# Two expert layers: unnormalised rows through the slots, a second LayerNorm behind them, and row writes without addition

### Which function is being tuned?

```
x = x + 0.5 * ffn(layernorm(x));  x = x + attention(layernorm(x));  x = x + 0.5 * ffn(layernorm(x))

ffn(xt):                                   # xt: 4096 tokens x 256, 8 experts, capacity C = 512
    probs = softmax(xt @ wg)               # wg: 256 x 8
    idx = argmax(probs);  mask = one_hot(idx)
    locations = cumsum(mask) - mask        # place of the token in its expert
    mask = mask * (locations < C)          # tokens over the capacity get nothing
    gate = sum(probs * mask)
    out[token] = gate * (xt[token] @ W[idx].T + b[idx])
```

### What does the change do?

In both expert layers:

- Each row of X gets four more columns, and the rows of X themselves are scattered into the slots, not normalised ones: a row carries token number, gate, reciprocal deviation and shift.
- ScalarE normalises (one activation a tile with scale and bias by partition) for the router, and again for each tile that comes back from the slots. VectorE's normalisation of the expert layers goes.
- In the logits the router becomes the stationary operand (padded to 32 columns) and the turned tokens the moving one, 512 at a time; the result is copied by ScalarE and transposed back by TensorE. The count of a round follows its logits directly, ahead of the next round's transposes.
- The expert stage works in 16 units of two tiles in place of eight of four; the ring of results keeps four units. The first expert's slots are loaded in two pieces.
- VectorE forms x + gate * y, and the indirect DMA writes the rows without adding.
- Layer 0 loads X over two queues and issues the load of rounds 2 and 3 and the fill of the slots inside the layer's own block.

```diff
-ROW = D + 2
+IDX, GATE, RSTD, SHIFT = D, D + 1, D + 2, D + 3
+ROW = D + 4
+HALF = 2
+HALVES = EXPERTS * BT // HALF
...
+def load_input(eng, m, io, r):
+
+    per = TILES // ROUNDS
+    eng.dma_start(m.X[:, r * per:(r + 1) * per, 0:D],
+                  io["x"][r * per * P:(r + 1) * per * P, :].rearrange("(i p) d -> p i d", p=P)).then_inc(m.x_in[r], 16)
...
+            load_input(act, m, io, 1)
...
+    def shift(self, dve, r):
+
+        at = slice(r * self.n, (r + 1) * self.n)
+        dve.wait_ge(self.rstd_done, r + 1)
+        self.nc.vector.scalar_tensor_tensor(out=self.m.X[:, at, SHIFT], in0=self.mean[:, at], scalar=-1.0,
+                                            in1=self.rstd[:, at], op0=ALU.mult, op1=ALU.mult)\
+            .then_inc(self.shift_done, 1)
...
+        lgt = st.enter_context(nc.psum_tensor(f"{tag}_lgt", [2 * COLS, BLOCK], F32))
+        lg = [st.enter_context(nc.psum_tensor(f"{tag}_lg{r}", [P, BT, 2, COLS], F32)) for r in range(2)]
+        xetp = [xtp[:, 0, u, :].rearrange("p (c t) -> p c t", c=KC) for u in range(2)]
+        yp = [xtp[:, 1, u, :] for u in range(2)]
...
+        LOADS = [(0, 1), (1, 1)] + [(2 * e, 2) for e in range(1, EXPERTS)]
...
+                for r in range(2, ROUNDS):
+                    load_input(sp, m, io, r)
+                fill_slots(sp, m, m.XS[0], m.filled[0])
...
+            per = HALF * P
+            for n, (u0, k) in enumerate(LOADS):
+                sp.dma_start(xe[:, u0:u0 + k, :, :].rearrange("p u t d -> p (u t) d"),
+                             xs[u0 * per:(u0 + k) * per, :].rearrange("(t p) d -> p t d", p=P)).then_inc(xe_in[n], 16)
...
-            def normalise(r):
-                dve.wait_ge(mo.rstd_done, r + 1)
-                for i in range(r * RT, (r + 1) * RT):
-                    mo.normalise(rows[:, i, 0:D], i).then_inc(xn_ready, 1)
...
             moments(0)
-            normalise(0)
             moments(1)
-            normalise(1)
-            moments(2)
             for r in range(ROUNDS):
                 choose(r)
                 place(r)
-                if r + 2 < ROUNDS:
-                    normalise(r + 2)
-                moments(r + 3)
+                moments(r + 2)
 
             dve.wait_ge(w_loaded, 32)
 
...
+            for u in range(HALVES):
+                dve.wait_ge(xe_in[load_of(u)], 16)
+                if u >= YRING:
+                    dve.wait_ge(added[u % YRING], u // YRING * (16 * HALF))
+                dve.wait_ge(yp_ready, u + 1)
+                pair = ye[:, u % YRING, :, :]
+                e = u * HALF // BT
+                nc.vector.tensor_tensor(pair, yp[u % 2].rearrange("p (t d) -> p t d", d=D),
+                                        bias[:, e:e + 1, :].to_broadcast([P, HALF, D]), ALU.add).then_inc(yp_read, 1)
+                dve.wait_ge(yp_read, u + 1)
+                for t in range(HALF):
+                    row = ye[:, u % YRING, t, :]
+                    nc.vector.scalar_tensor_tensor(out=row, in0=row, scalar=xe[:, u, t, GATE:GATE + 1],
+                                                   in1=xe[:, u, t, 0:D], op0=ALU.mult, op1=ALU.add)\
+                        .then_inc(ye_ready, 1)
...
-                        in_=rows[:, i, :], in_offset=None, bounds_check=TOKENS - 1,
-                        oob_is_err=False).then_inc(scattered, 16)
+            def scatter(i):
+                nc.gpsimd.indirect_dma_start(
+                    out=xs[:, :], out_offset=bass.IndirectOffsetOnAxis(ap=slot[:, i:i + 1], axis=0),
+                    in_=m.X[:, i, :], in_offset=None, bounds_check=TOKENS - 1,
+                    oob_is_err=False).then_inc(scattered, 16)
 
             for r in range(2):
                 if r in own_moments:
                     mo.gpsimd(pool, r)
+            pool.wait_ge(m.filled[layer], 16 * FILLS)
             for r in range(ROUNDS):
-                if r + 2 in own_moments:
-                    mo.gpsimd(pool, r + 2)
-                if r == 0:
-                    pool.wait_ge(m.filled[layer], 16 * FILLS)
-                scatter(r)
+                pool.wait_ge(slot_ready, r + 1)
+                for t in range(RT):
+                    if t == RT // 2 and r + 2 in own_moments:
+                        mo.gpsimd(pool, r + 2)
+                    scatter(r * RT + t)
...
             pool.wait_ge(m.stored[layer], (16, 16 * BLOCKS)[layer])
 
...
+                act.wait_ge(lgt_ready, r + 1)
+                if r >= 2:
+                    act.wait_ge(lg_ready, r - 1)
+                nc.scalar.activation(lgs[:, r % 2, :], lgt[:, :], ACT.Copy).then_inc(lgs_ready, 1)
+                act.wait_ge(z_ready, r + 1)
+                nc.scalar.activation(ez[:, r, :, :], z[:, r, :, :], ACT.Exp).then_inc(ez_ready, 1)
+
+            def slots_normalise(u):
+                act.wait_ge(xe_in[load_of(u)], 16)
+                if u >= 2:
+                    act.wait_ge(xetp_ready, u - 1)
+                for t in range(HALF):
+                    layer_norm(xen[:, u % 2, t, :], xe[:, u, t, :]).then_inc(xen_ready, 1)
+
+            slots_normalise(0)
+            for u in range(HALVES):
+                if u + 1 < HALVES:
+                    slots_normalise(u + 1)
+                act.wait_ge(xetp_ready, u + 1)
+                if u >= 2:
+                    act.wait_ge(yp_ready, u - 1)
+                nc.scalar.activation(xet[:, u % 2, :, :], xetp[u % 2], ACT.Copy).then_inc(xet_ready, 1)
...
             def turn(r):
                 for b in range(2):
+                    if r:
+                        pe.wait_ge(xt_ready, 2 * r - 1 + b)
                     for t in range(BT):
-                        i = 2 * BT * r + b * BT + t
-                        if t == 0:
-                            pe.wait_ge(xn_ready, i + BT)
-                            if r:
-                                pe.wait_ge(xt_ready, 2 * r - 1 + b)
+                        pe.wait_ge(xn_ready, r * RT + b * BT + t + 1)
                         for c in range(KC):
-                            last = pe.transpose(xtp[:, b, c, t * P:(t + 1) * P], rows[:, i, c * P:(c + 1) * P],
+                            last = pe.transpose(xtp[:, b, c, t * P:(t + 1) * P], xn[:, r % 2, b * BT + t, c * P:(c + 1) * P],
                                                 m.ident_f[:, :])
                     last.then_inc(xtp_ready, 1)
 
             def logits(r):
+                if r:
+                    pe.wait_ge(lgs_ready, r)
                 for b in range(2):
                     pe.wait_ge(xt_ready, 2 * r + b + 1)
-                    for t in range(BT):
-                        i = b * BT + t
-                        for c in range(KC):
-                            last = pe.matmul(lg[r % 2][:, i * EXPERTS:(i + 1) * EXPERTS], xt[:, r % 2, b, c, t * P:(t + 1) * P],
-                                             m.wg[:, c, :], start=(c == 0), stop=(c == KC - 1))
+                    for c in range(KC):
+                        last = pe.matmul(lgt[b * COLS:(b + 1) * COLS, :], m.wg[:, c, :], xt[:, r % 2, b, c, :],
+                                         start=(c == 0), stop=(c == KC - 1))
+                last.then_inc(lgt_ready, 1)
+                pe.wait_ge(lgs_ready, r + 1)
+                if r >= 2:
+                    pe.wait_ge(z_ready, r - 1)
+                for t in range(BT):
+                    last = pe.transpose(lg[r % 2][:, t, :, :].rearrange("p b e -> p (b e)"),
+                                        lgs[:, r % 2, t * P:(t + 1) * P], m.ident_f[0:2 * COLS, 0:2 * COLS])
                 last.then_inc(lg_ready, 1)
...
                 turn(r)
-                if r:
-                    count(r - 1)
                 logits(r)
-            count(ROUNDS - 1)
+                count(r)
 
             pe.wait_ge(w_loaded, 32)
...
+            def turn_slots(u):
+                pe.wait_ge(xen_ready, (u + 1) * HALF)
+                if u >= 2:
+                    pe.wait_ge(xet_ready, u - 1)
                 for c in range(KC):
-                    for t in range(BT):
...
+                    for t in range(HALF):
+                        last = pe.transpose(xetp[u % 2][:, c, t * P:(t + 1) * P], xen[:, u % 2, t, c * P:(c + 1) * P],
                                             m.ident_f[:, :])
                 last.then_inc(xetp_ready, 1)
 
...
+            turn_slots(0)
+            for u in range(HALVES):
+                if u + 1 < HALVES:
+                    turn_slots(u + 1)
+                pe.wait_ge(xet_ready, u + 1)
+                if u >= 2:
+                    pe.wait_ge(yp_read, u - 1)
+                for t in range(HALF):
+                    for c in range(KC):
+                        last = pe.matmul(yp[u % 2][:, t * D:(t + 1) * D], xet[:, u % 2, c, t * P:(t + 1) * P],
+                                         weights[:, u * HALF // BT, c, :], start=(c == 0), stop=(c == KC - 1))
+                last.then_inc(yp_ready, 1)
```

(128 more changed lines are left out.)

51 lines of the change are left out of this document (5 added, 46 removed).

### Where does the old version spend its time?

How to read it: one execution, slowest core, us unless ns; L and a number is a source line. 1 busy time by engine, 2 the same in 40 slices (tenths; PEclk the granted TensorE clock), 3 DMA queues, 4 the chain that set the end, 5 groups by cost and what they waited for, 6 DMA issues and landing times. The chain is left out here.

```text
span 1307.4 us, 37651 instructions
## 1 busy us (share of the span) xinstructions
PE 1079.4 (83%) x14072; PEld 586.4 (45%) x14072; DVE 931.1 (71%) x2546; ACT 637.0 (49%) x761; POOL 347.5 (27%) x448
## 2 busy tenths in 40 slices
PE   3937056887899999999899999899999999889380
PEld 3836033443344444444444444444444443579270
DVE  4625065788899989999899999899998970256150
ACT  1211011221467767767667767566766779622010
POOL 1648525522110110101101101101111110116486
PEclk9569578999799999999999999999999999985595
DMA  9756444443250120120120020030021000151564
GB/s 314 243 187 96 55 148 145 161 153 129 80 181 6 49 71 3 46 74 3 36 81 8 29 85 10 16 89 19 12 81 30 5 3 2 41 193 70 182 68 56
DMA packets 88310, 106.66 MB, mean 82 GB/s; under 512 B 23624, under 2 KB 77601, under 8 KB 87848
## 3 DMA queue, kind: packets, MB, share of 16 engines
q1 hardware_dynamic: 74752, 87.17, 20.5%
q0 software_dynamic: 12288, 16.22, 7.2%
q10 hardware_dynamic: 1088, 0.79, 0.2%
HBM read 53.94 MB, written 50.86 MB: 80 GB/s over the span
## 5 line engine op out<-in xcount | busy, mean ns | idle before, releaser
L953 ACT ACTIVATE at_e<-at_s 128x1024 f32<-128x1024 f32 (+3 forms) x640 | 540.8, 896 | 247.0 <-PE at_s L1149 246.3
L529 DVE TENSOR_REDUCE pm<-at_b 128x1 f32<-128x512 f32 x714 | 467.9, 685 | 38.9 <-PE at_b L518 37.8
L518 PE MATMUL at_b<-k,q 96*32 96x512 bf16 (+3 forms) x4704 | 388.2, 355 | 15.6 <-DVE pm L530 5.9
L1149 PE MATMUL at_s<-q,k 99*32 99x512 bf16 (+3 forms) x5120 | 352.3, 350 | 12.5 <-issue 6.8
L1112 PE MATMUL at_o<-at_e,v 128*32 128x512 f32 (+3 forms) x2560 | 300.1, 531 | 1.0 <-POOL at_e L926 1.0
L518 PEld LDWEIGHTS at_b<-k,q 96*32 96x32 bf16 x4704 | 130.6, 95 | 266.8 <-DVE pm L529 124.9
L926 POOL TENSOR_SCALAR_AFFINE_SELECT at_e<-at_e 128x256 f32<-128x256 f32 x256 | 102.7, 408 | 510.0 <-ACT at_e L953 506.8
L530 DVE CUSTOM_DVE_ANT_0 at_junk<-at_b,maskneg 128x128 bf16<-128x128 f32 (+1 forms) x462 | 220.5, 484 | 18.6 <-PE at_b L518 13.7
L1149 PEld LDWEIGHTS at_s<-q,k 99*32 99x32 bf16 x5120 | 134.0, 97 | 119.6 <-ACT at_e L953 30.9
L1112 PEld LDWEIGHTS at_o<-at_e,v 128*32 128x32 f32 x2560 | 82.8, 111 | 41.2 <-POOL at_e L926 4.2
L351 DVE TENSOR_TENSOR f_ye<-f_yp,f_be 128x512 f32<-128x512 f32 x32 | 22.1, 690 | 77.4 <-PE f_yp L492 64.4
(11 more groups left out here) (118 smaller groups left out, 942.1 us busy)
## 6 DMA issues: line engine op xcount, KB each, us to landing
slots<-empty SPq DMA_DIRECT2D x16, 516.0 KB, 8.8
f_xe<-slots SPq DMA_DIRECT2D x16, 516.0 KB, 7.2
q_parts<-pr_parts SPq DMA_DIRECT2D x8, 768.0 KB, 5.5
k_parts<-pr_parts SPq DMA_DIRECT2D x8, 768.0 KB, 3.7
q<-q_parts SPq DMA_DIRECT2D x32, 192.0 KB
k<-k_parts SPq DMA_DIRECT2D x32, 192.0 KB
X<-x SPq DMA_DIRECT2D x4, 1024.0 KB, 10.0
sum<-X SPq DMA_DIRECT2D x1, 4096.0 KB, 14.5
```

What stands on the lines that cost most here:

```text
L518: last = pe.matmul(bank[q:q + cols, 0:width], m.Q[s][0:ROWS, w, h, t % BT * P + q:t % BT * P + q + cols], m.K[s][0:ROWS, c, h, 0:width], s ...
L529: return nc.vector.tensor_reduce(out, bank[:, 0:width], AX.X, ALU.max)
L953: nc.scalar.activation(ex[n % ERING][:, 2 * half:2 * half + 2, off:WIN], score[half][:, :, off:WIN], ACT.Exp).then_inc(exp_done, 1)
L1149: last = pe.matmul(score[half][k:k + COLS, h, off:WIN], K[s][:, kb // BT, hh, key:key + COLS], Q[s][:, w, hh, off:WIN], start=True, stop=True)
```

### How fast was the old version?

| | |
|---|---|
| median of 3 runs | 1320.98 us (1317.86 to 1325.06) |
| profiled execution: time, span | 1309.21 us, 1307.4 us |
| busy in the span: TensorE, VectorE, ScalarE, GpSimd | 1079.4, 931.1, 637.0, 347.5 us |
| GpSimd, 64 scatters into the slots (L368) | 63.2 us, mean 987 ns |
| GpSimd, 32 row writes of layer 0 and 32 of layer 1 (L388) | 49.5 and 49.8 us, mean 1546 and 1557 ns |

### What did the forecast say?

GpSimd's row writes were taken to set the end of each expert layer's second half; 36 us from plain writes and 4 us from sooner starts, first half even, took about 40 us off 1320.98: 1281 us, 8 in 10 between 1267 and 1299.

### What happened to the run time?

Faster: a run takes 4.0% less time than it did.

| | before | after |
|---|---|---|
| median of the runs | 1319.7 us (4 runs, 1317.86 to 1325.06) | 1268.55 us (4 runs, 1266.68 to 1269.34) |
| ratio | | 0.9604, 95% interval 0.9573 to 0.9635 |
| span of the profiled execution | 1307.4 us | 1267.3 us |
| TensorE, VectorE, ScalarE, GpSimd busy | 1079.4, 931.1, 637.0, 347.5 us | 1064.0, 918.0, 706.8, 310.8 us |

The account below looks back on a forecast made before the run.

Parts of the forecast that it names:

- the addition in the row writes: Second half of each expert layer: without adding, a write's pitch falls from 1.84 to 1.27 us, 36 us in all.
- TensorE can follow at 1.1 us a tile: Expert stage: TensorE's work overlaps to some 4.4 us for four tiles, 1.1 us a tile, under the writes' 1.27.
- ScalarE's normalisation hides in the expert stage at an estimated 0.4 us a tile: Expert stage: two normalisations and half a copy make 1.4 us of ScalarE for two tiles, which hides.
- The smaller first unit lets the writes start 2 us sooner in each layer: Start of the row writes: some 2 us sooner a layer, estimated from half of the first transposes and products.
- The first half loses as much as it wins: Up to the last scatter: layer 0 ends scatters perhaps 3 us sooner, layer 1 perhaps 3 us later.
- The loads: Start of layer 0: moments, beginning at 14.20 us behind the fill's issue, can start some 4 us sooner.
- The logits: Router products of a round: eight wide ones may take as long as the 32 products' 6.97 us; copy and transposes follow.
- The chain of a round: Each round as one chain through ScalarE, TensorE and VectorE: 10 to 13 us, where eight scatters need 10.2 us.

### Why was the prediction right, and where it was mis-sized?

**The main cause is the addition in the row writes.** The prediction said that without it a write takes the scatter's pitch (the time from one to the next), 1.27 in place of 1.84 us, and that this gives 36 us in the two layers. Right to the microsecond: the runs of writes went from 58.92 to 41.00 and from 59.28 to 41.18 us, and GpSimd's instruction from 1.54 to 0.97 us. With the addition taken out alone, the kernel before took 1279.03 us beside 1314.23 us on the same chip, and the two layers 35.7 us less, as much as its runs of writes became shorter (41.28 and 41.22 us). That is 35.7 of the 52.2 us by which the change made the layers shorter. The packets of the software queue halved with the addition alone (12288 to 6144). The Trainium skill ("Perfetto Trace Analysis", section "DMA Instruction — SWDGE (GPSIMD)") says that the profiled end of such an instruction is the end of descriptor generation, not of the data movement; the traces agree that data land later than that end, since in the kernel before the write that began at 1268.36 us ended 1.56 us later and VectorE was released by its landing at 1272.07 us:

```profile
1268.36 1.56 POOL L388 DMA_INDIRECT out<-f_ye,f_xe  x1 [0.30 <-issue]
...
1272.07 0.69 DVE L351 TENSOR_TENSOR f_ye<-f_yp,f_be 128x512 f32<-128x512 f32 x1 [4.77 <-DMA out<-f_ye,f_xe]
```

GpSimd was the limit: its writes follow each other 0.30 us apart in both kernels. What became shorter is its instruction. A queue that holds GpSimd up because it is full is an unlikely cause, since the first write of a run, behind a pause of more than 12 us, took as long as the later ones (1.57 us at 94.36 us); it was not tried apart.

**TensorE can follow at 1.1 us a tile:** right, 2.17 us for two tiles. The two-tile units were not needed for it; with four-tile units and plain writes the run took the same 41.2 us.

**ScalarE's normalisation hides in the expert stage at an estimated 0.4 us a tile:** it took 0.54 us, with the copy 1.68 us for two tiles in place of the estimated 1.4, and hid under two row writes' 2.56 us.

**The smaller first unit lets the writes start 2 us sooner in each layer:** wrong. From the last scatter to the first write it took 12.44 for 12.25 us and 13.28 for 13.46 us. In layer 1 the chain that ended last shows the first slots landing in 2.81 instead of 3.80 us, but two normalisations, 1.10 us together, now stand between them and the transposes.

**"The first half loses as much as it wins":** this is the step that failed. The first half, up to the last scatter, was to end 3 us sooner in layer 0 and 3 us later in layer 1; it ended 11.0 and 3.8 us sooner, 14.8 us in all. In both kernels GpSimd never waited longer than its usual 0.31 us once a layer's scatters had begun, so the gain lies ahead of the first scatter.

Layer 0 won 7.26 us ahead of the first moments and 5.1 us from there to the first scatter; the scatters themselves took 1.4 us longer, because two of GpSimd's steps to the deviations now stand among them instead of one.

- The loads were mis-sized: moments can start "some 4 us sooner", and they started 7.26 us sooner (14.20 to 6.94 us). With the loads and the fill put back alone, layer 0 is 6.9 us longer, so the head start reaches the end.
- A wait for VectorE ahead of the first choice was left out of the forecast. In the kernel before the first round's logits were done at 28.62 us, but VectorE normalised round 1 and took the moments of round 2 before it chose, at 34.17 us. After, it chose 0.03 us behind the logits, which it got no sooner, counted from the first moments (14.81 us for 14.42):

```profile
24.80 3.82 PE L442 MATMUL f_lg<-router,f_xt 128*128 128x8 f32 x32
27.93 2.67 DVE L199 TENSOR_SCALAR f_rows<-X,f_mean,f_rstd 128x256 f32<-128x256 f32 x8 [1.76 <-POOL f_rstd L195]
30.51 2.70 DVE L176 BATCH_NORM_STATS2 f_stats<-X 128x6 f32<-128x256 f32 x8
34.17 0.22 DVE L285 TENSOR_REDUCE f_lmax<-f_lg 128x8 f32<-128x64 f32 x1
...
21.78 0.23 DVE L311 TENSOR_REDUCE f_lmax<-f_lg 128x8 f32<-128x64 f32 x1 [3.51 <-PE f_lg L489]
```

With VectorE's normalisation put back alone, the first scatter of layer 0 comes 1.55 us later, counted from the first moments; the moments of round 2 were not put back ahead of the choice.

Layer 1's first scatter came 3.65 us sooner instead of 3 us later:

- The logits were mis-sized: "eight wide ones may take as long" as 6.97 us, and they took 2.7 to 3.2 us. The 6.97 us was itself not every round's: in the kernel before six rounds took 6.8 to 7.0 us, at a listed granted clock of 0.50, and two took 3.8 and 4.0 us, at 1.00 and 0.93. The wide products of the changed kernel ran at 0.74 to 1.00, so how much of the difference is the clock is open. In the narrow form the weight loads (of the stationary operand) fill the stretch (6.90 of 6.96 us in the first round of the changed kernel with narrow logits put back); the wide form loads 32 columns eight times in place of 128 columns 32 times, 0.6 to 0.8 us in a round. The Trainium skill ("TensorE: Matmul & The Clock Gate", section "LDWEIGHTS (loading the stationary operand)") says that the columns set a load's time; the traces agree only in part: the float32 loads for the router's products have means of 268 and 332 ns for 128 columns in the kernel before and 122 ns for 32 after, but other float32 loads of 128 columns have 140 to 226 ns, and the attention's bf16 loads of 32 columns have 95 and 97 ns where bf16 loads of 128 have 97 to 128.
- The chain of a round was put at 10 to 13 us, and this was about right: from one round's choice of experts to the next it took 9.66 to 10.07 us, or 11.9 to 12.4 us where VectorE waited for GpSimd's step to the deviations. What failed is that it should cost: eight scatters take GpSimd 10.2 us, and with that step among them GpSimd's own round is as long (12.09 us from 27.02 to 39.11).
- By the chains of waits the shorter products give 3.4 us, and the counting product, which no longer stands behind 3.5 us of the next round's transposes, about as much. ScalarE's slower normalisation (0.5), the way back of the logits (1.2) and the choice, which those transposes used to hide (1.5), take 3.2 us back.

What is left after the writes (35.7) and the loads (7.0) is 9.5 us, of which 7.8 lie ahead of the last scatter: the new order of a round. It is not to be split further. With the logits put back to the narrow form alone the layers took 11.4 us more, with the router's normalisation put back to VectorE alone 10.4 us more, each more than all of it. The new order has little slack, and either lengthening lets GpSimd run dry (waits of 2.6 and 3.06 us for slots that were not there before). Both figures are from one profile each. The medians of these two kernels, 1270.6 and 1270.39 us, do not show them: against their runs of the kernel before they are 43.6 and 43.8 us shorter, where the change was 51.2. With the old loads that figure is 37.1, 14 us less than the change where the layers say 7, so medians do not settle effects of this size.

The range, 1267 to 1299 us, held the time by 1.55 us at its lower edge. The mechanism behind 36 of the 40 us forecast was right; that the rest fitted is in part luck, since two misses had opposite signs: 14.8 us of the first half that were not forecast, less the 4 us of sooner writes that did not come, make the 11 us between forecast and result.

### What carries over to other kernels?

Where GpSimd's indirect writes follow each other without waiting, price the option on them: here adding in the DMA cost 0.57 us a write. Carrying the old row along so that VectorE adds it cost nothing that the run of writes shows (41.0 and 41.2 us, against 41.3 and 41.2 us with x left out), because VectorE had room: it was busy for 23.5 of these 41.2 us. Price a chain of small products by its weight loads, and try swapping the operands if the small one can be stationary. When a new order makes a stage one chain beside a paced engine, compare its length from round to round with the pace: as long as it is under, that length is free here; what stands ahead of the paced engine's first instruction is not, and there a wait for an engine busy with later rounds counts too (5.5 us before the first choice of layer 0).

### What did the runs show of the hardware?

The same 32 narrow products took 3.8 to 7.0 us. In the kernel before, the granted clock listed for the stretch ordered them. Two of its stretches (length; busy time and count of TensorE products, weight loads, VectorE, ScalarE, GpSimd; granted clock; DMA share; GB/s):

```profile
24.60:28.60 4.00, 4.00 (x34) 3.93 (x32) 2.11 (x12) 1.02 (x1) 1.64 (x1) 1.00 0.46 163
...
1201.60:1208.50 6.90, 6.90 (x37) 6.86 (x34) 1.92 (x9) 0.70 (x1) 5.38 (x6) 0.50 0.31 112
```

In the changed kernel with narrow logits it did not order them all:

```profile
18.00:25.00 7.00, 6.96 (x32) 6.90 (x32) 0.17 (x1) 0.89 (x1) 0.40 (x1) 1.00 1.01 402
...
43.50:47.90 4.40, 4.34 (x32) 4.27 (x32) 2.34 (x12) 0.89 (x1) 3.47 (x5) 0.83 1.02 359
55.40:62.40 7.00, 6.96 (x32) 6.88 (x32) 0.00 (x0) 1.02 (x1) 5.35 (x6) 0.50 0.30 105
```

There 7.0 us stand at a listed clock of 1.00 (2.4 GHz) and at 0.50 (1.2 GHz), 4.3 us at 0.83. What sets the one or the other was not tried. The eight wide products took 2.7 to 3.2 us in the eight stretches of the changed kernel, with listed clocks from 0.74 to 1.00.
